# The mix stage with its head pairs in opposite phase, and the deviations' inverse roots on GpSimd

## The edit

Each of the four banks now holds either kind of scores at another time than its neighbours. In step `j` an "opening" makes the first scores of heads 0 and 1 of sample `j` and the transposed scores of heads 2 and 3 of sample `j-2`; a "closing", behind the gate product, makes the transposed scores of heads 0 and 1 of sample `j-1` and the first scores of heads 2 and 3 of sample `j`. Between them come one maximum and one exponential each. The transposed scores are written in four matmuls of 128 columns a head, in turn with the first scores, in place of one of 512. The value product stands behind the closing, and the transpose of the maxima at the end of the step; `qA` has two buffers, and the exponentials of heads 0 and 1 have two. The keys are projected after the queries. The square roots and reciprocals of both layer norms become a multiply-add and a power of -0.5 on GpSimd; its two instructions work on 128x16 numbers per group.

```diff
-        qA = tmp("qA", [P, NE, P])
-        exT = tmp("exT", [P, NH, BANK])
+        qA = [tmp(f"qA{i}", [P, NE, P]) for i in range(2)]
+        exT = [tmp("exT_first", [P, 2, 2, BANK]), tmp("exT_last", [P, 2, BANK])]
...
-        PIECES = {(0, "a"): KX, (0, "b"): KSX, (0, "d"): KK, (1, "a"): KQ, (1, "d"): KQ + 1, (2, "a"): KQ + 2, (2, "d"): KQ + 3, (3, "d"): KV}
+        PIECES = {(0, "a"): KX, (0, "b"): KSX, (0, "d"): KQ, (1, "a"): KQ + 1, (1, "d"): KQ + 2, (2, "a"): KQ + 3, (2, "d"): KK, (3, "d"): KV}
...
+            def inverse(v, first, signal, count):
+
+                mark(pool, s_poolmark)
+                pool.tensor_scalar(v[:, :], v[:, :], 1.0 / DH, 1e-8, ALU.mult, ALU.add).then_inc(first, 1)
+                pool.wait_ge(first, count + 1)
+                mark(pool, s_poolmark)
+                pool.tensor_tensor(v[:, :], v[:, :], mhalf[:, 0:1].broadcast_to((P, GR)), ALU.pow).then_inc(signal, 1)
...
+                late = group_at(it, r, has, 10)
+                if late:
+                    pool.wait_ge(s_c, late[0] * LINKS + 13)
+                    inverse(istd, s_var, s_std, late[0])
+                late = group_at(it, r, has, 18)
+                if late:
+                    pool.wait_ge(s_tx, (late[0] + 1) * XL)
+                    inverse(hstd, s_hvar, s_hstd, late[0])
...
-            def scores(it, r):
-                j, g, b4, gp = it * 8 + r, it * 2 + r // GB, r % GB, r // GB
+            def first_scores(it, r, heads, e):
+                gp, b4 = r // GB, r % GB
                 cols = slice(b4 * P, b4 * P + P)
-                for n in range(NH):
-                    if n % 2 == 0:
-                        ge(pe, s_exp, 2 * j - 3 + n // 2)
-                    mask(causal, n)
-                if b4 == 0:
+                for n in heads:
+                    rows = slice(n * HP, (n + 1) * HP)
+                    m = pe.matmul(pS[:, n, e * P:(e + 1) * P], qT[gp][rows, e, cols], kT[gp][rows, cols],
+                                  start=False, stop=(e == NE - 1))
+                return m
+
+            def second_scores(it, r, lag, heads, e):
+                g, gp, b4 = earlier(it, r, lag)
+                cols = slice(b4 * P, b4 * P + P)
+                for n in heads:
+                    rows = slice(n * HP, (n + 1) * HP)
+                    m = pe.matmul(pS[:, n, e * P:(e + 1) * P], kT[gp][rows, cols], qA[(r - lag) % 2][rows, e, :],
+                                  start=False, stop=(e == NE - 1))
+                return m
+
+            FIRST, LAST = (0, 1), (2, 3)
+
+            def opening(it, r, has):
+
+                j, g = it * 8 + r, it * 2 + r // GB
+                if has(0):
+                    if has(2):
+                        pe.wait_ge(s_exp, 2 * j - 3)
+                    elif has(1):
+                        pe.wait_ge(s_max, 2 * j - 1)
+                    for n in FIRST:
+                        mask(causal, n)
+                if has(2):
+                    pe.wait_ge(s_max, bound(2 * j, 2 * B))
+                    if not has(0):
+                        pe.wait_ge(s_exp, 2 * j - 4)
+                    for n in LAST:
+                        mask(causalT, n)
+                if has(0) and r % GB == 0:
                     pe.wait_ge(s_qev, g * QP + KV)
                 for e in range(NE):
-                    for n in range(NH):
-                        rows = slice(n * HP, (n + 1) * HP)
-                        m = pe.matmul(pS[:, n, e * P:(e + 1) * P], qT[gp][rows, e, cols], kT[gp][rows, cols],
-                                      start=False, stop=(e == NE - 1))
-                m.then_inc(s_s, 1)
-
-            def scores_T(it, r):
-                g, gp, b4 = earlier(it, r, 1)
+                    if has(0):
+                        m = first_scores(it, r, FIRST, e)
+                    if has(2):
+                        m = second_scores(it, r, 2, LAST, e)
+                if has(0) or has(2):
+                    m.then_inc(s_s, 1)
+
+            def closing(it, r, has):
+
                 j = it * 8 + r
-                cols = slice(b4 * P, b4 * P + P)
-                for n in range(NH):
-                    if n % 2 == 0:
-                        pe.wait_ge(s_max, bound(2 * j + n // 2 + 1, 2 * B))
-                    mask(causalT, n)
-                pe.wait_ge(s_qa, j)
-                for n in range(NH):
-                    rows = slice(n * HP, (n + 1) * HP)
-                    m = pe.matmul(pS[:, n, :], kT[gp][rows, cols], qA[rows, :, :].rearrange("p e s -> p (e s)"), start=False, stop=True)
-                m.then_inc(s_sT, 1)
+                if has(1):
+                    pe.wait_ge(s_max, bound(2 * j + 1, 2 * B))
+                    if not has(0):
+                        pe.wait_ge(s_exp, 2 * j - 3)
+                    for n in FIRST:
+                        mask(causalT, n)
+                if has(0):
+                    if has(2):
+                        pe.wait_ge(s_exp, 2 * j - 2)
+                    elif has(1):
+                        pe.wait_ge(s_max, 2 * j)
+                    for n in LAST:
+                        mask(causal, n)
+                if has(1):
+                    pe.wait_ge(s_qa, j)
+                for e in range(NE):
+                    if has(1):
+                        m = second_scores(it, r, 1, FIRST, e)
+                    if has(0):
+                        m = first_scores(it, r, LAST, e)
+                if has(0) or has(1):
+                    m.then_inc(s_s, 1)
 
             def body(it, r, has):
                 j, g, gp = it * 8 + r, it * 2 + r // GB, r // GB
-                if has(0):
-                    scores(it, r)
+                opening(it, r, has)
                 through_pM(it, r, has, "a")
-                if has(2):
-                    g2, gp2, b2 = earlier(it, r, 2)
-                    if b2 == 0:
-                        pe.wait_ge(s_qev, g2 * QP + QP)
-                    pe.wait_ge(s_exp, 2 * j - 2)
-                    ge(pe, s_om, j - 2)
-                    for n in range(NH):
-                        m = pe.matmul(pO[n * HP:(n + 1) * HP, :], v1[gp2][:, b2, n * HP:(n + 1) * HP], exT[:, n, :], start=True, stop=True)
-                    m.then_inc(s_pv, 1)
                 at = group_at(it, r, has, 24)
                 if at:
                     pe.wait_ge(s_tev, count_of(at[0], X4))
                     for e in range(NE):
                         m = pe.matmul(pG[:, e * WG:(e + 1) * WG], om[:, e, :], selg[:, e, :], start=True, stop=True)
                     m.then_inc(s_gl, 1)
+                closing(it, r, has)
                 through_pM(it, r, has, "b")
-                if has(1):
-                    scores_T(it, r)
+                if has(2):
+                    g2, gp2, b2 = earlier(it, r, 2)
+                    if b2 == 0:
+                        pe.wait_ge(s_qev, g2 * QP + QP)
+                    pe.wait_ge(s_exp, 2 * j - 2)
+                    ge(pe, s_om, j - 2)
+                    for n in range(NH):
+                        e = exT[0][:, r % 2, n, :] if n in FIRST else exT[1][:, n - 2, :]
+                        m = pe.matmul(pO[n * HP:(n + 1) * HP, :], v1[gp2][:, b2, n * HP:(n + 1) * HP], e, start=True, stop=True)
+                    m.then_inc(s_pv, 1)
+                through_pM(it, r, has, "d")
                 if has(0):
                     pe.wait_ge(s_max, 2 * j + 2)
                     for e in range(NE):
                         m = pe.transpose(pT[:, e, :], mx[:, e, :], ident[:, :])
                     m.then_inc(s_t, 1)
-                through_pM(it, r, has, "d")
             steps(pe, B, LAG, 8, body)
...
+                if has(2):
+                    act.wait_ge(s_s, 2 * j + 1)
+                    ge(act, s_pv, j - 2)
+                    act.activation(exT[1][:, :, :], pS[:, 2:4, :], ACT.Exp, scale=SCALE).then_inc(s_exp, 1)
...
+                if has(1):
+                    act.wait_ge(s_s, 2 * j + 2)
+                    act.activation(exT[0][:, (r - 1) % 2, :, :], pS[:, 0:2, :], ACT.Exp, scale=SCALE).then_inc(s_exp, 1)
                 through_pM(it, r, has, "b")
-                if has(1):
-                    act.wait_ge(s_sT, j)
-                    for p in range(2):
-                        ns = slice(2 * p, 2 * p + 2)
-                        act.activation(exT[:, ns, :], pS[:, ns, :], ACT.Exp, scale=SCALE).then_inc(s_exp, 1)
                 through_pM(it, r, has, "d")
-                at = group_at(it, r, has, 10)
-                if at:
-                    act.wait_ge(s_c, at[0] * LINKS + 13)
-                    act.activation(istd[:, :], istd[:, :], ACT.Sqrt, bias=epsc[:, 0:1], scale=1.0 / DH).then_inc(s_std, 1)
-                at = group_at(it, r, has, 18)
-                if at:
-                    act.wait_ge(s_tx, (at[0] + 1) * XL)
-                    act.activation(hstd[:, :], hstd[:, :], ACT.Sqrt, bias=epsc[:, 0:1], scale=1.0 / DH).then_inc(s_hstd, 1)
...
```

(75 more changed lines are left out.)

## What the kernel has to compute

```python
q = jnp.einsum('bnsd,neod->bneso', sx, wq)
k = jnp.einsum('bnsd,nod->bnso', sx, wk)
v = jnp.einsum('bnsd,nod->bnso', sx, wv)
scores = jnp.einsum('bnesd,bntd->bnest', q, k) * d ** 0.5 + causal
att = jax.nn.softmax(scores, axis=-1)
qkv = jnp.einsum('bnest,bntd->bnesd', att, v)
...
hn = layernorm(mixed + resid, ln_g, ln_b)
...
hx = layernorm(hx + fx, fnorm_g, fnorm_b)
```

## The kernel as it stood

| | |
|---|---|
| Time, median of 3 runs | 2246.06 us |
| Profiled execution: time / span | 2242.05 us / 2240.3 us |
| Busy over the span: TensorE, VectorE, ScalarE, GpSimd | 89%, 55%, 47%, 27% |
| Mix, 1900 to 2000 us: TensorE, VectorE, ScalarE, GpSimd busy | 91.97, 71.44, 52.59, 19.99 us |
| Mix, 2000 to 2100 us: the same | 91.66, 72.58, 51.18, 23.51 us |
| Granted TensorE clock in these two windows | 0.98 of full speed |
| Last 40.3 us of the span: TensorE busy, granted clock | 15.08 us, 0.50 |

### Profiler output for the unedited kernel

The page is one execution under the profiler, slowest core; times in us unless marked ns, Lnnn a source line. Parts: engine busy times, 40 slices in busy tenths (PEclk is TensorE's granted clock), DMA queues, the critical chain, the costliest instruction groups (busy, mean ns, idle before and its releaser), DMA issues. The chain is left out here.

```text
span 2240.3 us, 48003 instructions
## 1 busy us (share of the span) xinstructions
PE 1988.9 (89%) x17971; PEld 1330.8 (59%) x17971; DVE 1240.0 (55%) x2010; ACT 1058.7 (47%) x2528; POOL 613.6 (27%) x1292
## 2 busy tenths in 40 slices
PE   3999999999999869999749999998499998988984
PEld 2777777777777658887624655555144554544542
DVE  4666656566566445554452333333445776766775
ACT  1565556555566533333223444444144554545554
POOL 1344334343343300000911333333001112121214
PEclk6999999999999979999657999999599999999995
DMA  2000000000000010000000000000000000000000
GB/s 78 20 11 11 10 19 10 10 10 10 19 0 1 1 39 1 0 0 0 1 0 1 2 0 0 0 0 2 0 1 2 2 4 5 7 4 7 4 6 15
DMA packets 17324, 17.51 MB, mean 8 GB/s; under 512 B 11568, under 2 KB 13776, under 8 KB 17168
## 3 DMA queue, kind: packets, MB, share of 16 engines
q1 hardware_dynamic: 17168, 15.43, 2.4%
HBM read 13.32 MB, written 2.10 MB: 7 GB/s over the span
## 5 line engine op out<-in xcount | busy, mean ns | idle before, releaser
L461 PE MATMUL pc<-cv_h,cv_ws 128*128 128x512 f32 x2112 | 558.7, 410 | 10.2 <-POOL cv_h L337 10.2
L461 PEld LDWEIGHTS pc<-cv_h,cv_ws 128*128 128x128 f32 x2112 | 387.5, 192 | 110.2 <-POOL cv_h L334 9.4
L1893 DVE TENSOR_REDUCE mx_mx<-mx_pS 128x8 f32<-128x1024 f32 x128 | 150.7, 1219 | 71.8 <-PE mx_pS L1618 70.2
L638 DVE SCALAR_TENSOR_TENSOR cv_h<-pa,cv_h 128x512 fp32r<-128x512 f32 x256 | 164.6, 683 | 40.1 <-ACT cv_h L526 40.1
L805 PE MATMUL ml_p<-ml_z1s,ml_w2s 128*128 128x512 f32 x768 | 179.8, 393 | 0.0
L805 PEld LDWEIGHTS ml_p<-ml_z1s,ml_w2s 128*128 128x128 f32 x768 | 144.2, 189 | 29.5
L526 ACT ACTIVATE cv_h<-pa 128x512 fp32r<-128x512 f32 x256 | 137.8, 588 | 49.5 <-PE pa L415 32.5
L540 ACT ACTIVATE tok<-pt 128x128 f32<-128x128 f32 x448 | 117.7, 280 | 80.5 <-PE pt L427 80.5
L320 POOL CAST cv_h<-cv_h 128x508 fp32r<-128x508 f32 x64 | 38.9, 607 | 416.0 <-DVE cv_h L638 416.0
L1748 ACT ACTIVATE mx_exT<-mx_pS 128x1024 f32<-128x1024 f32 x128 | 124.1, 1021 | 51.1 <-PE mx_pS L1633 51.0
L533 ACT ACTIVATE tok<-pc,cv_bc 128x512 f32<-128x512 f32 x112 | 77.1, 689 | 119.5 <-PE pc L461 119.5
(11 more groups left out here) (275 smaller groups left out, 3950.4 us busy)
## 6 DMA issues: line engine op xcount, KB each, us to landing
cv_xw<-x SPq DMA_DIRECT2D x16, 512.0 KB, 3.5
out<-tok SPq DMA_DIRECT2D x16, 128.0 KB, 2.0
weights<-mlp_w SPq DMA_DIRECT2D x1, 1024.0 KB, 8.0
feat<-w SPq DMA_DIRECT2D x1, 512.0 KB, 6.0
feat<-w SPq DMA_DIRECT2D x2, 256.0 KB, 6.8
weights<-masks SPq DMA_DIRECT2D x1, 512.0 KB, 3.6
weights<-ffq SPq DMA_DIRECT2D x1, 320.0 KB, 3.8
weights<-mlp_w SPq DMA_DIRECT2D x1, 256.0 KB, 5.1
```

The lines of the kernel that those rows point to most:

```text
L461: m = pe.matmul(pc[:, b, :], ws[:, a, first_tap[kind] + k, :], src[k][:, c], start=(at == 0), stop=(at == total - 1))
L638: dve.scalar_tensor_tensor(phases0(buf, LO, q), windows0(q), 0.0, phases0(buf, HI, q).bitcast(F32), ALU.max, ALU.subtract).then_inc(s_a0fr ...
L1893: dve.tensor_reduce(mx[:, :, :].rearrange("p e (n c) -> p n e c", c=HP)[:, ns, :, DH], pS[:, ns, :].rearrange("p n (e t) -> p n e t", e=NE ...
```

## Timing with the edit

Run time went down by 1.7%.

The changed kernel takes 2209.35 us (median, 2205.80 to 2212.07) against 2247.30 us of the kernel before in the same comparison: 38 us less, ratio 0.9831 with a 95% interval of 0.9816 to 0.9847. Its profiled execution took 2205.80 us, span 2202.9 us.

A forecast was written before the change was run, and what follows sets the result against it. TensorE, partly waiting for ScalarE, was taken to pace the mix stage. Most of 0.74 us plus about 0.3 saved, less 0.25 for new waits, takes steps from 9.09 to about 8.3 us; 64 steps: 2246 to 2196 us, range 2168 to 2228.

The forecast's parts named there:

- the waits of 0.74 us a step: Mix stage, TensorE ahead of the first scores' mask matmuls: waits for exponentials to empty the banks, most of 0.74 us removed.
- The half masks issued apart: Mix stage, TensorE's mask matmuls: issuing the halves apart was to give back about 0.3 us more a step.
- New waits for the maxima: Mix stage, second half round waiting for the first maximum on VectorE: put at 0.25 us a step.
- A step falls from 9.09 to about 8.3 us: Mix stage, whole step: the fall over 64 steps was to make 50 us.
- The table switches go to GpSimd, which has idle time: ScalarE ahead of the exponentials: two square roots' table switches, 1.28 us each, move to GpSimd; no separate saving stated.
- VectorE works in order, and if each step waits 1.3 us more, 2279 us: Strongest opposing case: gate and second-layer work between VectorE's maxima makes a step 9.6 us; slower overall given 0.11.

## Afterwards

### Why the prediction was right

The forecast was 2196 us, 50 us less; measured were 2209.35 us, 38 us less. **The main cause: with the head pairs in opposite phase TensorE no longer stops for the exponentials ahead of its masks.** Between 1640 and 2130 us the masks waited 26.1 us for ScalarE by the profile before the change (21.1 us for exponentials, and 5.0 us that belong to the loop's jumps) and not at all after it, while waits for VectorE's maxima rose only from 0.7 to 5.4 us. The opposite phase with everything that comes with it, but with the square roots left on ScalarE, took 2221.12 us against 2245.93 us (ratio 0.9891): 25 of the 38 us. Merely giving TensorE the value product to do during the exponentials, with all heads in the same phase, the powers on GpSimd and VectorE's masking moved along, took 2282.41 us: the exponentials' waits vanished and 21.8 us for maxima and 14.4 us for hidden values of the MLP came in their place. So the gain came with the splitting of the heads, by which one pair's maximum runs beside the other pair's exponential, and not with that reordering. Other orders in the same phase, the keys projected after the queries and the transposed scores in four matmuls were not tried by themselves.

The gain is made up so. Windows from the first masks to the opening masks of the last sample (length, busy us and count of TensorE, its weight loads, VectorE, ScalarE, GpSimd; granted clock; DMA), the kernel before and the changed kernel:

```profile
1617.73:2169.91 552.18, 510.21 (x6277) 271.54 (x6277) 378.26 (x643) 282.19 (x464) 99.36 (x112) 0.99 0.02 4
...
1617.09:2130.10 513.01, 494.30 (x7741) 318.65 (x7740) 372.94 (x618) 251.16 (x413) 178.48 (x163) 0.98 0.02 5
```

Of the 39.2 us, 23.3 us are idle time of TensorE (42.0 us before, 18.7 after): 29.7 us of waits put down to exponentials are gone, and waits for maxima rose from 2.9 to 6.5 us. The other 15.9 us are busy time. They are not the clock, which reads 0.99 before and 0.98 after. As an estimate they are masks that no longer stand apart: 0.3 to 0.4 us a step would be 19 to 25 us in 63 steps; what takes a part of that back was not told apart.

Point by point:

- *Forecast: the waits of 0.74 us a step all stand ahead of the masks because the exponentials have not emptied the banks.* This term was mis-sized, by half. The sum was 17.5 us for exponentials and 7.0 us called "issue" in 33 steps. The second part is not theirs: three gaps, as many as the loop jumps back, which stayed (7.7 us after). And 5.0 us of the first part are three waits at the same jumps, where the masks began 1.66 us after the exponential that they needed; with the powers as the only change these gaps (1.61, 1.66 and 1.85 us) are no longer put down to an exponential. The 12.5 us left are 0.38 us a step.
- *The half masks issued apart give back about 0.3 us more.* Right in kind. Before, 1.11 us passed from the first half masks to the scores in a step where 0.36 us was printed as idle; after, the same way takes 0.37 to 0.41 us. The first half's 0.41 us counts as busy though nothing follows it. So 0.3 to 0.4 us of the wait hid in busy time.
- *New waits for the maxima cost 0.25 us a step.* Too much: 5.4 us in 490 us, less than 0.1 us a step. This error and that of the first term cancel in part, so the sum came nearer than its terms. With the sizes read from the traces it would be 0.38 and some 0.35 less 0.09, or 0.64 us a step, an estimate; 39.2 us in 63 steps are 0.62. The mechanism was right, and the closeness of the sum owes something to luck.
- *A step falls from 9.09 to about 8.3 us.* It fell to 8.39 us in the middle of the stage. Taking 64 times the difference was too much, because the steps are not all alike: from the first masks to the opening masks of the last sample (63 steps), 1617.73 to 2169.91 us became 1617.09 to 2130.10 us, 552.2 against 513.0 us, or 8.76 against 8.14 us a step. That is 39.2 us less. From there to the end of the span it is 72.8 us after against 70.4 before: 2.4 us given back.
- *The table switches go to GpSimd, which has idle time.* They got no price in the sum, and alone they bring nothing: with the powers as the only change the kernel took 2246.58 us (ratio 0.9997, 0.9983 to 1.0011). The waits for exponentials fell by 2.8 us there, and the end of the span became 5.2 us longer. With the heads in opposite phase they are worth about 13 us (2209.35 against 2221.12 us, each with its own comparison: 0.9831 and 0.9891). The switches then stand right ahead of the exponential that the next half round needs: two loads of 1.28 us and two roots in a row, 3.1 us, and TensorE waited for that exponential 13 times, 7.0 us. The rest is in part an estimate (some 4 us of masks apart) and in part open. Before the change the load back ran from 2033.13 to 2034.41 us while the transposed scores were still on TensorE until 2034.0 us, so little of it showed. The gain of the two parts is more than the sum of each alone (25 and 0 us).
- *VectorE works in order, and if each step waits 1.3 us more, 2279 us.* It did not come in this change, but waits on VectorE of this kind are what came when the value product and the masking were moved with all heads in the same phase: 2282.41 us. That the two times are so near is chance; the waits there (21.8 and 14.4 us in 490 us) are some 0.7 us a step, not 1.3.

The 2.4 us given back stand at the end, where little runs beside the group's chain, and they are the powers' doing. With the roots left on ScalarE in the changed kernel this end takes 68.9 us, so the powers cost 4.0 us of it; with the powers as the only change it takes 75.5 us, 5.2 us more than before. TensorE's waits there for GpSimd, in the kernel before (from 2165 us on):

```profile
PE mx_pM L1591 <- POOL mx_hx L1491: 1.9, 1, 1.9
```

and in the changed kernel (from 2130 us on):

```profile
PE mx_pM L1608 <- POOL mx_hx L1500: 7.6, 2, 6.3
```

This wait is 1.9 us with the roots left on ScalarE and 7.7 us with the powers as the only change, so it comes and goes with the powers. The wait for the gate's input fell from 5.4 to 2.7 us, so the balance of the two is 3.0 us. A power takes 2.90 us on GpSimd and stands in that chain.

### What to carry to other kernels

Where two engines take turns on the same banks, split the work into two halves and run them in opposite phase: one half's maximum then runs beside the other half's exponential, and the engine in the middle keeps its order without idling. In the one order tried here, moving filler work into one of the two waits only lengthened the other. A table switch or a slow instruction that costs nothing in one schedule can stand in the critical place of the next, so try both parts together before dropping the one that alone brings nothing. And before a wait is put into a sum, compare its end with the end of the work that it is put down to: where that work ended long before, as at the loop's jumps here, the wait is not that work's to give back.

### What the runs showed of the hardware that was not expected

**A power on GpSimd is dear.** On 128x16 numbers it takes 2.90 us, where the multiply-add of the same shape takes 0.20 us. In the middle of the stage TensorE shows no wait for it; at the end of the span the powers cost 4 to 5 us.

**The clock fell after some of the gaps at the loop's jump and not after others.** Windows of the kernel before around such a gap (busy us and count of TensorE, its weight loads, VectorE, ScalarE, GpSimd; granted clock; DMA):

```profile
2036.00:2038.00 2.00, 0.64 (x11) 0.27 (x12) 1.53 (x5) 0.99 (x3) 0.15 (x1) 1.00 0.03 8
2038.00:2040.00 2.00, 0.00 (x0) 0.00 (x0) 0.00 (x0) 0.00 (x0) 1.15 (x2) 1.00 0.00 0
2040.00:2042.00 2.00, 1.96 (x37) 1.60 (x36) 0.00 (x0) 0.00 (x0) 0.00 (x0) 0.68 0.03 8
2042.00:2044.00 2.00, 2.00 (x14) 0.49 (x10) 1.78 (x2) 0.38 (x1) 0.00 (x0) 0.50 0.00 0
```

and of the changed kernel:

```profile
2006.00:2008.00 2.00, 0.82 (x8) 0.58 (x6) 1.48 (x4) 0.74 (x2) 0.24 (x1) 1.00 0.03 8
2008.00:2010.00 2.00, 0.66 (x20) 0.45 (x24) 0.69 (x1) 0.00 (x0) 1.06 (x2) 1.00 0.03 8
2010.00:2012.00 2.00, 2.00 (x42) 1.88 (x43) 0.93 (x1) 0.85 (x1) 0.00 (x0) 1.00 0.00 0
```

and of the changed kernel with the square roots left on ScalarE:

```profile
2024.00:2026.00 2.00, 0.00 (x0) 0.01 (x1) 1.43 (x4) 0.00 (x0) 0.68 (x2) 1.00 0.00 0
2026.00:2028.00 2.00, 1.98 (x47) 1.76 (x48) 0.15 (x1) 0.00 (x0) 0.63 (x1) 0.69 0.03 8
2028.00:2030.00 2.00, 2.00 (x16) 1.78 (x13) 1.49 (x3) 1.30 (x2) 0.00 (x0) 0.50 0.00 0
```

Before, TensorE was idle 1.63 us, ran 0.64 us of masks, and was idle 2.29 us more; then it had half its clock (0.50, the lower of its two levels, 1.2 GHz), and the first scores took 1.80 us in place of 1.17. In the changed kernel one gap of 2.52 us stands alone, and the clock stayed at 1.00. With the roots on ScalarE one gap of 2.38 us stands alone too, yet the clock fell. In the kernel with the value product moved it fell behind a gap of only 1.30 us: the first matmul behind the gap began at 2041.00 us, and from 2042 to 2044 us the clock reads 0.51. So the length of the gap did not decide it in these traces; what did stays open. What it costs can be read: before, three stretches of 20 us read 0.91 between 1640 and 2110 us, each at such a gap, which is some 5 us of full clock in all, an estimate; after the change none does there (one does from 2110 to 2130 us, past the loop). The whole stage gained nothing by it, since from 1620 to 1640 us, where the stage begins, the clock reads 0.75 after the change and 0.98 before, which is some 5 us too.

**VectorE waits for GpSimd on one kind of instruction.** The addition of 128x256 numbers in the second layer's work took 0.43 us in its quickest execution before the change, 1.41 us in the median, and 2.04 us in the median after it. In the trace after, one began at 1946.03 us and took 2.04 us, while GpSimd's product of 128x1024 ran from 1945.60 to 1947.79 us. Reductions, which read one operand from PSUM, kept 1.22 us throughout. The Trainium skill, page "SBUF — State Buffer", section "SBUF: two separate sides", says that a VectorE instruction with two SBUF inputs and a GpSimd instruction that reads SBUF exclude each other for a whole instruction; the trace agrees, for the 2.04 us end about 0.3 us after the product's end. The other executions bear it out: the same addition took 0.43 us with nothing beside it on GpSimd (at 2224.02 us before the change), 0.87 us beside an instruction of 0.72 us (with the value product moved), 1.41 us beside one of 1.27 us (before the change), and each of the held ones ended about 0.3 us after GpSimd's instruction.

**A table load ran before the data of the instruction behind it was there, and no pause followed it.** With the square roots left on ScalarE in the changed kernel, a load ran from 2016.59 us for 1.28 us, and the exponential began at 2017.88 us. The Trainium skill, page "ScalarE: Activation LUTs", section "What ACT_TABLE_LOAD costs", gives about 1283 ns for the load, which the rows have to the nanosecond, and about 1380 ns of draining with it, which no row here shows: between the load's end (2017.87 us) and the exponential lies 0.01 us, and between the end of the root ahead of it (2016.57 us) and the load 0.02 us. In the kernel before, a load ran from 2033.13 to 2034.41 us while the scores that the exponential needed ran until 2034.0 us.
